# Token-layer tasks reordered with routing in the next step, and score products padded with rows of zeros

### What does this kernel compute?

```python
x = L0_attn_x                                              # (4, 1024, 128)
x = _layernorm(x + attention(x, W_qkv, W_o))               # 16 heads of 8, causal
x = _layernorm(x + ffn(x))                                 # 128 -> 512 -> 512 -> 512 -> 128
x = _layernorm(x + scan_layer(x))                          # x + out, so 2x + out in all
x = _layernorm(x + moe(x))                                 # a shared expert, and the best of 8

# attention
scores = jnp.einsum('bhqd,bhkd->bhqk', q, k) * scale
scores = scores - slopes * rel                             # rel = key position - query position
weights = jax.nn.softmax(jnp.where(causal_mask, jnp.finfo(scores.dtype).min, scores), axis=-1)
# ffn
h = jax.nn.silu(_tlin(x, w1_w, w1_s)) * _tlin(x, w2_w, w2_s)
h = jax.nn.gelu(_tlin(h, h1_w, h1_s), approximate=False)
h = jax.nn.gelu(_tlin(h, h2_w, h2_s), approximate=False)
return _tlin(h, w3_w, w3_s)
# scan layer: gate, value; h[t] = (1 - gate) * h[t-1] + gate * sv
# moe: shared = geglu(x, w1s, w2s, w3s); idx = argmax(x @ Wg); final = geglu by expert idx
```

### What was edited?

The score operands grow to 64 rows of each half: `MAX_ROWS` becomes 62 and `ROWS` 64. The keys get eleven rows of zeros and two rows of ones, the queries three of ones and eleven of zeros, loaded once as constants (eight more transfers of constants in all); the position rows of the keys are loaded for each iteration as before, without the two rows of ones. In `TOKEN_STEP`, `turn3` and `route` move from the end of a step into the next one, `scan_in` and `scan_mid` stand ahead of `norm_mix` pieces 3 to 6, the first piece of `hid2` ahead of `scan_out`, and the second ahead of `turn1`.

```diff
--- before.py
+++ after.py
@@ -35,9 +35,10 @@
 AHEAD = 4
 LAG = 2
 PART_ROWS = SLOTS * HDIM
-MAX_ROWS = PART_ROWS + 3
-ROWS = MAX_ROWS + 2
+LINE_ROWS = 3
 HALF = 64
+ROWS = HALF
+MAX_ROWS = ROWS - 2
 CHUNKS = SEQ // GROUP
 STEPS = [(c, kb) for c in range(CHUNKS) for kb in range((c + 1) * GROUP_TILES)]
 NSTEPS = len(STEPS)
@@ -163,17 +164,19 @@
     start = 2.0 ** -0.5
     slopes = np.asarray([start * start ** i for i in range(HEADS)], np.float32)
     line = -(slopes[:, None] * np.arange(SEQ, dtype=np.float32)[None, :]).astype(np.float32)
-    rows = np.ones((HEADS, ROWS - PART_ROWS, SEQ), np.float32)
-    for n in range(3):
+    rows = np.ones((HEADS, LINE_ROWS, SEQ), np.float32)
+    for n in range(LINE_ROWS):
         rows[:, n] = (bf16_bits(line).astype(np.uint32) << 16).view(np.float32)
         line = line - rows[:, n]
+    filler = np.ones((ROWS - PART_ROWS, 2, SEQ), np.float32)
+    filler[LINE_ROWS:MAX_ROWS - PART_ROWS] = 0.0
     r = np.arange(P)
     eye = np.eye(P, dtype=np.float32)
     before = (r[None, :] < r[:, None]).astype(np.float32)
 
     return {
         "key_rows": bf16_bits(rows),
-        "one_rows": bf16_bits(np.ones((3, 2, SEQ))),
+        "one_rows": bf16_bits(filler),
         "mask": bf16_bits(half_masks()),
         "eye": eye,
         "earlier": np.ascontiguousarray(before.T),
@@ -269,7 +272,7 @@
         self.part = self.probs[:, :, :, :].rearrange("p s j n -> p (s j n)").bitcast(BF16)[:, 0:2 * 2 * PARTS * SEQ]
         self.part = self.part.rearrange("p (u w s t) -> p u w s t", u=2, w=2, s=PARTS)
         self.parts_out, self.OUTS = [sem("parts_out0"), sem("parts_out1")], 2 * 16
-        self.const_in, self.CONST_IN = [sem("const_in0"), sem("const_in1")], (4 * 16, 2 * (AHEAD - 1) * 16)
+        self.const_in, self.CONST_IN = [sem("const_in0"), sem("const_in1")], (6 * 16, 4 * (AHEAD - 1) * 16)
         self.heads_in, self.HEADS_IN = [sem(f"heads_in{u}") for u in range(AHEAD)], 2 * (2 * len(RUNS) + 1) * 16
 
     def wait_parts(self, eng):
@@ -293,7 +296,9 @@
         for u in buffers:
             for a in range(2):
                 sp.dma_start(self.queries[u][self.of(a, PART_ROWS, MAX_ROWS), :, :],
-                             self.n.ins["one_rows"]).then_inc(self.const_in[min(buffers)], 16)
+                             self.n.ins["one_rows"][0:MAX_ROWS - PART_ROWS]).then_inc(self.const_in[min(buffers)], 16)
+                sp.dma_start(self.keys[u][self.of(a, PART_ROWS + LINE_ROWS, ROWS), :, :],
+                             self.n.ins["one_rows"][LINE_ROWS:ROWS - PART_ROWS]).then_inc(self.const_in[min(buffers)], 16)
 
     def load(self, sp, i, u):
 
@@ -310,7 +315,7 @@
                     sp.dma_start(rows[u][to, :, :], src).then_inc(self.heads_in[u], 16)
                 first += count
             src = self.n.ins["key_rows"].rearrange("(g r a) n t -> g a n r t", g=QUAD, a=2)[bass.ds(g, 1), a]
-            sp.dma_start(self.keys[u][self.of(a, PART_ROWS, ROWS), :, :],
+            sp.dma_start(self.keys[u][self.of(a, PART_ROWS, PART_ROWS + LINE_ROWS), :, :],
                          src.rearrange("g n r t -> (g n) r t")).then_inc(self.heads_in[u], 16)
 
 
@@ -823,16 +828,16 @@
 
 
 TOKEN_STEP = (
-    ("norm_down", 0, -1), ("gate0", 0, 0), ("gate0", 1, 0), ("split0", 0, 0), ("norm_down", 1, -1), ("split0", 1, 0),
-    ("gate0", 2, 0), ("gate0", 3, 0), ("gate_s", 0, -2), ("norm_down", 2, -1), ("split0", 2, 0), ("split0", 3, 0),
-    ("gate_s", 1, -2), ("norm_down", 3, -1), ("attn", 0, 1), ("norm_down", 4, -1), ("gate_s", 2, -2),
-    ("gate_s", 3, -2), ("hid1", 0, 0), ("rank", 0, -2), ("norm_down", 5, -1), ("norm_down", 6, -1),
+    ("norm_down", 0, -1), ("gate0", 0, 0), ("turn3", 0, -2), ("gate0", 1, 0), ("split0", 0, 0), ("norm_down", 1, -1),
+    ("split0", 1, 0), ("gate0", 2, 0), ("gate0", 3, 0), ("route", 0, -2), ("gate_s", 0, -2), ("norm_down", 2, -1),
+    ("split0", 2, 0), ("split0", 3, 0), ("gate_s", 1, -2), ("norm_down", 3, -1), ("attn", 0, 1), ("norm_down", 4, -1),
+    ("gate_s", 2, -2), ("gate_s", 3, -2), ("hid1", 0, 0), ("rank", 0, -2), ("norm_down", 5, -1), ("norm_down", 6, -1),
     ("scatter", 0, -2), ("down_s", 0, -2), ("turn2", 0, -1), ("mix", 0, 1), ("norm_mix", 0, 1), ("norm_mix", 1, 1),
-    ("norm_mix", 2, 1), ("hid1", 1, 0), ("scan_in", 0, -1), ("norm_mix", 3, 1), ("norm_mix", 4, 1),
-    ("norm_mix", 5, 1), ("hid1", 2, 0), ("scan_mid", 0, -1), ("norm_mix", 6, 1), ("hid1", 3, 0), ("take", 0, 2),
-    ("scan_out", 0, -1), ("hid2", 0, 0), ("norm_scan", 0, -1), ("norm_scan", 1, -1), ("norm_scan", 2, -1),
+    ("norm_mix", 2, 1), ("hid1", 1, 0), ("scan_in", 0, -1), ("hid1", 2, 0), ("scan_mid", 0, -1), ("norm_mix", 3, 1),
+    ("norm_mix", 4, 1), ("norm_mix", 5, 1), ("norm_mix", 6, 1), ("hid1", 3, 0), ("take", 0, 2), ("hid2", 0, 0),
+    ("scan_out", 0, -1), ("norm_scan", 0, -1), ("norm_scan", 1, -1), ("norm_scan", 2, -1), ("hid2", 1, 0),
     ("turn1", 0, 1), ("norm_scan", 3, -1), ("norm_scan", 4, -1), ("norm_scan", 5, -1), ("norm_scan", 6, -1),
-    ("hid2", 1, 0), ("hid2", 2, 0), ("turn3", 0, -1), ("hid2", 3, 0), ("route", 0, -1), ("down", 0, 0),
+    ("hid2", 2, 0), ("hid2", 3, 0), ("down", 0, 0),
 )
 
 BANK_OF = {"attn": "turn", "turn1": "turn", "turn2": "turn", "turn3": "turn",
```

### What does the profiler show before the change?

One profiled execution on the slowest core, in us unless ns is written; L12 is line 12 of the kernel. 1 busy time (PEld: TensorE's weight loads), 2 busy tenths in 40 slices (PEclk: granted clock), 3 DMA queues, 4 the chain that ended last, 5 costly groups with the idle time before them and its releaser, 6 DMA issues. The chain is left out here.

```text
span 1148.9 us, 23280 instructions
## 1 busy us (share of the span) xinstructions
PE 948.7 (83%) x6922; PEld 585.1 (51%) x6923; DVE 831.6 (72%) x2174; ACT 557.9 (49%) x861; POOL 314.0 (27%) x446
## 2 busy tenths in 40 slices
PE   6699999899989999882878787878788875389993
PEld 4333434344434433222657676767666664268882
DVE  5897999799969989693466868666686654366774
ACT  5206776666757777771544243434344331154441
POOL 5402222122222222240332313233141310223323
PEclk9658999999989999995989899989898996699997
DMA  4510111101110110145000000000000000412210
GB/s 160 192 72 4 36 38 37 40 24 36 36 34 26 35 32 3 29 126 202 10 10 1 29 1 29 1 28 17 11 19 1 19 15 5 166 34 66 68 46 28
DMA packets 30681, 50.69 MB, mean 44 GB/s; under 512 B 7448, under 2 KB 20248, under 8 KB 30192
## 3 DMA queue, kind: packets, MB, share of 16 engines
q1 hardware_dynamic: 27760, 42.51, 11.3%
q0 software_dynamic: 2816, 6.84, 1.7%
HBM read 33.84 MB, written 15.23 MB: 43 GB/s over the span
## 5 line engine op out<-in xcount | busy, mean ns | idle before, releaser
L708 ACT ACTIVATE probs<-ps_score 128x1024 f32<-128x1024 f32 (+3 forms) x384 | 290.6, 814 | 173.6 <-PE ps_score L625 172.3
L730 DVE TENSOR_REDUCE row_max<-ps_ring 128x1 f32<-128x512 f32 (+2 forms) x448 | 265.2, 645 | 36.5 <-PE ps_ring L604 24.7
L604 PE MATMUL ps_ring<-k_rows,q_rows 51*128 51x512 bf16 (+3 forms) x768 | 216.8, 355 | 21.1 <-DVE row_max L730 8.3
L583 POOL TENSOR_SCALAR_AFFINE_SELECT probs<-probs 128x256 f32<-128x256 f32 x256 | 105.2, 417 | 355.3 <-ACT probs L708 352.6
L642 PE MATMUL ps_out<-probs,v_quad 128*16 128x512 f32 (+3 forms) x1536 | 165.5, 504 | 1.2 <-POOL probs L583 0.6
L625 PE MATMUL ps_score<-q_rows,k_rows 53*128 53x512 bf16 (+3 forms) x768 | 151.0, 338 | 15.9 <-issue 7.7
L604 PEld LDWEIGHTS ps_ring<-k_rows,q_rows 51*128 51x128 bf16 x768 | 65.5, 95 | 188.1 <-DVE row_max L730 111.6
L1080 PE MATMUL ps_pair<-x_t,upper_parts 128*128 128x512 f32 x288 | 94.2, 423 | 21.6 <-DVE gated L1304 8.0
L730 DVE TENSOR_REDUCE row_max_late<-ps_ring 128x2 f32<-128x256 f32 (+2 forms) x192 | 103.8, 594 | 6.5 <-PE ps_ring L610 4.9
L610 PE MATMUL ps_ring<-mask 64*128 64x64 bf16 x1024 | 98.1, 197 | 0.0
L610 PEld LDWEIGHTS ps_ring<-mask 64*128 64x128 bf16 x1024 | 84.4, 101 | 24.5 <-issue 7.7
(11 more groups left out here) (184 smaller groups left out, 1548.9 us busy)
## 6 DMA issues: line engine op xcount, KB each, us to landing
qk_parts<-probs SPq DMA_DIRECT2D x8, 768.0 KB, 5.7
expert_rows<-slots SPq DMA_DIRECT2D x40, 128.5 KB, 2.1
sb_e<-in_e SPq DMA_DIRECT2D x2, 2048.0 KB, 11.9
q_rows<-qk_parts SPq DMA_DIRECT2D x32, 96.0 KB
k_rows<-qk_parts SPq DMA_DIRECT2D x32, 96.0 KB
q_rows<-qk_parts SPq DMA_DIRECT2D x32, 64.0 KB
k_rows<-qk_parts SPq DMA_DIRECT2D x32, 64.0 KB
x_g<-in_x SPq DMA_DIRECT2D x8, 256.0 KB, 3.1
```

The costliest lines, as they stand in the source:

```text
L583: pool.affine_select(out=tile, in_=tile, compare_op=ALU.is_ge, fill=0.0, base=0, pattern=[[0, 2], [1, P]], channel_multiplier=-1).then_inc ...
L604: last = pe.matmul(out, q_rows[u][row(a, 0, MAX_ROWS), pair, qb * P:(qb + 1) * P], k_rows[u][row(a, 0, MAX_ROWS), pair, k0:k0 + nk], start ...
L708: act.activation(probs[:, s % (LAG + 1), 2 * pair:2 * pair + 2, span(s):GROUP], ps_score[:, 2 * pair:2 * pair + 2, span(s):GROUP], ACT.Exp ...
L730: dve.tensor_reduce(out, ps_ring[:, place[1], 0:len(heads) * nk].rearrange("p (m k) -> p m k", k=nk), axis=AX.X, op=ALU.max).then_inc(ring ...
```

### How fast was the old version?

| what | value |
|---|---|
| median of 3 runs | 1152.88 us (1152.8 to 1152.9) |
| the profiled execution | 1150.7 us, its span 1148.9 us |
| granted TensorE clock, mean over the span | 0.909 |
| PE busy | 948.7 us (83%) |
| DVE busy | 831.6 us (72%) |
| ACT busy | 557.9 us (49%) |
| POOL busy | 314.0 us (27%) |

### Faster or slower?

New time over old: 0.9609, so faster.

The changed kernel takes 1107.13 us (1106.79 to 1109.46, 4 runs) against 1152.84 us before; the ratio is 0.9609, 95% interval 0.9593 to 0.9626, so 3.9% or about 46 us faster. The profiled execution took 1106.79 us, its span is 1104.9 us, 44.0 us under that of before.

What follows compares the result with a forecast made beforehand. TensorE carries the token step but waits for VectorE. Per step, 3 us filled, 1 for slow work, nearly 2 for moves, less about 1.5, give about 4.5, 31 over seven; rows add 1: 1121 us, range 1100 to 1140.

Steps and rivals of the forecast that it cites:

- The wait forecast to go: TensorE's wait for `state` before the scan's output product, 30.2 us in seven waits; 3 of 5 us taken as filled.
- the slow work behind the wait: Token layers: eight products behind the 4.96 us wait took 3.27 us against 2.09 elsewhere; 1 us counted as gained.
- its largest wait, 5 us for the scan's state: Token layers, TensorE before the scan's output product: the first quarter of `hid2` fills 3 of the 5 us.
- Moving the third transpose and the routing into the next step: Token layers: behind a gate product of the next step, where the norm is long done, it takes away nearly 2 us.
- VectorE's routing chain: Token layers: now stands between the two gate stages; estimated to cost about 1.5 us against the gain.
- 4.5 us for each of seven steps: Token layers: the net gain of the new order per step, 31 us in all.
- The rows of zeros cost nothing and bring 1 us: Attention's score products: 62 and 64 rows instead of 51 and 53 cost nothing; 1 us counted for the granted clock.
- The way to a slower kernel, longer products: Attention: fuller score products take 40 ns longer on each of 1,536, 31 us given back, 1156 us; slower had chance 0.08.

### Why was the prediction right, and which terms were mis-sized?

The prediction gave 1121 us, 32 us faster, in a range of 1100 to 1140 us; the kernel took 1107.13 us, 46 us faster. The main cause of the outcome is the new order of the token tasks: alone it measured 40.1 us faster (1108.75 against 1148.88 us), and a step of the token layers went from 51.2 to 45.2 us. The wait forecast to go is the one that went. The step gained 6 us where 4.5 us were forecast, nearly all of the difference in one term, the slow work behind the wait; and 7 of the 44 us in the traces lay ahead of the first scan, where the prediction counted 1 us.

- **TensorE is what the step waits for, and its largest wait, 5 us for the scan's state, can be filled with the first quarter of the second hidden layer.** Right. In the changed trace the scan ends before that quarter does, and the scan's output product follows without a wait; two short waits for the quarter's own input, 1.2 us a step, stand in its place. The prediction took 3 us of the 5 as filled. With only the third transpose and the routing moved, and the wait filled with useless products, a step takes 48.3 us; the whole order takes 45.2, so the scan's moves were worth 3.1 us beyond what the clock gave.
- **The slow work behind the wait costs 1 us.** This term was mis-sized: it measured 2.2 us a step. Filling the wait with useless products took a step from 50.5 to 48.3 us, and the scan's output product and the eight products behind it from 2.05 and 3.71 us to 1.16 and 2.10 us. In the kernel before the granted clock from 640 to 880 us was 0.94; under the new order it is 0.99 to 1.00, that is nearly always 2.4 GHz. The trace before showed the price, and the prediction read only part of it: the 1.2 us of the eight products (3.27 against 2.09 us at full clock). It left out the output product, which took 2.05 us, where attention's eight products of the same shape took 1.16 us (first line below). The Trainium skill, in "TensorE: Matmul & The Clock Gate", section "What's actually happening", says that the throttled state is the default and that activity releases it. The trace agrees for this wait: the products behind it ran at a granted clock of 0.50, and behind filled time at 1.00. That activity releases it shows only in the end: with the scan's part of the order alone TensorE was busy for 12 us at 0.50 before the clock rose.
- **Moving the third transpose and the routing into the next step is worth nearly 2 us, less 1.5 for VectorE's routing chain: 0.5 us.** The difference came out, 0.7 us a step for this move alone (51.2 to 50.5 us; 1145.73 against 1148.88 us in all), but by luck, for both its terms were too large. The 11.3 us of waits in six, from which 2 us a step were read, hold one of 6.9 us with the last group, which the changed kernel keeps (7.1 us); the others are 0.9 us each (second line below). What stood against the move came to some 0.2 us a step, an estimate from these 0.9 and 0.7 us; no run shows the 1.5. The sum also took the moves as independent, and they are not. The scan's moves without this one measured 17 us slower (1166.12 us): the third transpose then waits 4.9 us for a norm on VectorE that begins 11.1 to 11.6 us after the scan (9.8 to 11.0 before), so the wait only changes its place, and the half clock behind it reaches further. The two moves alone sum to 14 us slower and are 40 us faster together.
- **4.5 us for each of seven steps.** Measured 6.0 us (0.7 + 2.2 + 3.1) for six steps with the order alone. With the whole change six steps gave 37 us in the traces, the seventh, to the last scan, 0.5 us, and the stretch from attention to the first scan 3 us (79.0 to 79.5 us in the four traces with the scan's moves, 81.4 to 82.4 in the four without).
- **The rows of zeros cost nothing and bring 1 us.** Right as to the cost: products of 128 and 256 columns take 219 and 272 ns with 62 rows as with 51. With them alone the kernel measured about 3 us less, a ratio of 0.997 (0.9949 to 0.9991), where 1 us was counted. In the traces of the two kernels that have them attention returns from half to full clock at 91 us, in five kernels without them at 96 to 97 us, and in a sixth at 106 us. Whether the rows cause this, and whether it is all of the 3 us, isn't settled, since the return moves by 10 us and the end of attention varies by 7 us between the traces of kernels without them (517.9 to 525.3 us).
- **The way to a slower kernel, longer products, did not come.** The single products kept their times.

The lines of the trace before on which the two mis-sized terms rest, from TensorE's timeline at 778 to 826 us and from the waits from 640 to 880 us:

```profile
799.26 1.16 PE L1066 MATMUL ps_tok<-sb_wo_t,attn_t 128*128 128x128 f32 x8
```

```profile
PE ps_turn L1059 <- DVE group_slots L244: 4.5, 5, 1.0
```

Not tried was the quarter of the second hidden layer ahead of the scan's output product without the scan's earlier place on VectorE, so how the 3.1 us divide between these two is open.

### What carries over to other kernels?

An engine that walks a fixed list can keep its wait when only one of its waits is moved: here the 5 us went from the scan's output product to the third transpose. When one is filled, look at once at the next task whose input another engine makes at its own time, and move the two together. A wait of TensorE costs more than its length when the trace shows a lower granted clock behind it; price it by all the products in that stretch, each against the same products elsewhere at full clock. To tell the two costs apart, fill the wait with useless products: what the time falls by then is the clock's, as long as the filling ends before the wait does. Ahead of the third transpose it left no wait, and the time fell by less than expected.

### What did the runs show of the hardware?

The stretch at half clock behind one and the same wait had two lengths. With the scan's part of the order alone, behind waits of 4.84 and 4.87 us, TensorE came back to full clock about 3 us after its first product in two steps and 12 to 13 us after it in two others, although it was busy throughout. In the first of the long ones:

```profile
726.00:728.00 2.00, 2.00 (x11) 2.00 (x11) 0.76 (x4) 0.10 (x1) 0.00 (x0) 0.50 0.00 0
728.00:730.00 2.00, 2.00 (x11) 2.00 (x11) 0.38 (x2) 0.00 (x0) 0.00 (x0) 0.50 0.01 4
730.00:732.00 2.00, 2.00 (x13) 2.00 (x12) 0.00 (x0) 0.00 (x0) 0.00 (x0) 0.59 0.01 4
732.00:734.00 2.00, 2.00 (x15) 1.79 (x15) 0.69 (x1) 0.51 (x1) 0.00 (x0) 1.00 0.00 0
```

The fields are the stretch and its length, then busy time of PE, PEld, DVE, ACT and POOL, the granted clock, DMA share and GB/s. The two lengths made steps of 52 and of 56 us in one run. Why the lengths differ was not tested.

The second is the return to full clock in attention. The same products in the same order, with eleven rows of zeros more, showed a granted clock of 0.74 and 0.76 from 87 to 95 us, where the six traces without them show 0.50. That the rows bring this is not shown: five of the six came back at 96 to 97 us and one at 106 us with the same attention, and the change also adds eight transfers of constants ahead of it.
